# Opening graph by graph, one cross product accumulated in PSUM, head scores of opposite sign, last adds on GpSimd

**Trace summary.** One profiled execution on the slowest core, in us unless ns is written; L12 is line 12 of the kernel. 1 busy time (PEld: TensorE's weight loads), 2 busy tenths in 40 slices (PEclk: granted clock), 3 DMA queues, 4 the chain that ended last, 5 costly groups with the idle time before them and its releaser, 6 DMA issues.

```text
span 388.4 us, 6611 instructions; the slowest of 8 cores (384.2 to 388.4 us)
## 1 busy us (share of the span) xinstructions
PE 369.9 (95%) x2264; PEld 329.2 (85%) x2264; DVE 302.4 (78%) x1006; ACT 167.9 (43%) x377; POOL 111.5 (29%) x195
## 2 busy tenths in 40 slices
PE   5899999999999999998999999999999989998975
PEld 5898898898898898895897897897896868888975
DVE  4679899889768688999567797896997966568832
ACT  2523443352350432353456214344325477687830
POOL 3300770851831972923910100000001280000000
PEclk9899999999999999999999999999999999999985
DMA  7998911001003001101000023000000000000101
GB/s 179 305 245 243 175 61 60 3 2 61 1 2 121 2 1 62 61 2 61 2 2 1 2 64 121 0 0 2 0 2 1 0 2 3 21 22 23 42 20 41
DMA packets 9616, 19.55 MB, mean 50 GB/s; under 512 B 1648, under 2 KB 6640, under 8 KB 9456
## 3 DMA queue, kind: packets, MB, share of 16 engines
q1 hardware_dynamic: 9584, 19.14, 17.1%
HBM read 17.57 MB, written 1.57 MB: 49 GB/s over the span
## 4 chain that ended last, share of the span: by engine, by line
PE 82%; DVE 8%; ACT 4%; issue 2%; DMA 2%; POOL 1%; SPq 1%; DVEq 0%
PE bank L116 20%; PE bank L118 19%; PE bank L117 19%; PE bank L620 4%; PE bank L412 4%; PE bank L413 4%; PE bank L605 3%; PE bank L346 3%; PE bank L384 2%; DMA raw_weights<-in_weights 2%; ACT h L673 1%; DVE hT L884 1%; PE bank L593 1%; PE bank L528 1%; ACT hT L678 1%
## 5 line engine op out<-in xcount | busy, mean ns | idle before, releaser
L116 PE MATMUL bank<-weights_high,hT 128*128 128x384 f32 x288 | 102.2, 355 | 4.9 <-DVE hT L884 3.0
L118 PE MATMUL bank<-weights_high,hT 128*128 128x384 f32 x288 | 97.6, 339 | 0.0
L117 PE MATMUL bank<-weights_low,hT 128*128 128x384 f32 x288 | 97.6, 339 | 0.0
L116 PEld LDWEIGHTS bank<-weights_high,hT 128*128 128x128 f32 x288 | 55.0, 191 | 6.7 <-DVE hT L884 3.3
L117 PEld LDWEIGHTS bank<-weights_low,hT 128*128 128x128 f32 x288 | 55.1, 191 | 0.9
L118 PEld LDWEIGHTS bank<-weights_high,hT 128*128 128x128 f32 x288 | 54.8, 190 | 0.0
L904 DVE TENSOR_TENSOR proj<-bank,directed_bias 128x384 f32<-128x384 f32 x72 | 38.9, 551 | 15.3 <-PE bank L118 15.3
L116 PE MATMUL bank<-hT,weights_high 128*128 128x512 f32 x108 | 43.3, 401 | 0.9 <-DVE hT L884 0.4
L118 PE MATMUL bank<-hT,weights_low 128*128 128x512 f32 x108 | 42.1, 390 | 0.0
L117 PE MATMUL bank<-hT,weights_high 128*128 128x512 f32 x108 | 42.1, 390 | 0.0
L884 DVE SCALAR_TENSOR_TENSOR hT<-bank,hT 128x384 fp32r<-128x384 f32 x48 | 24.7, 550 | 12.0 <-ACT hT L678 12.0
(11 more groups left out here) (123 smaller groups left out, 775.4 us busy)
## 6 DMA issues: line engine op xcount, KB each, us to landing
raw_weights<-in_weights SPq DMA_DIRECT2D x17, 576.0 KB, 5.3
out<-features SPq DMA_DIRECT2D x8, 192.0 KB, 1.9
directed_bias<-in_directed_bias SPq DMA_DIRECT2D x1, 1152.0 KB, 16.5
features<-in_x SPq DMA_DIRECT2D x4, 192.0 KB, 3.7
features<-in_x SPq DMA_DIRECT2D x1, 768.0 KB, 13.0
raw_weights<-in_weights SPq DMA_DIRECT2D x3, 192.0 KB, 6.2
directed_bias<-in_directed_bias SPq DMA_DIRECT2D x3, 192.0 KB, 9.5
directed_gamma<-in_directed_gamma SPq DMA_DIRECT2D x1, 576.0 KB, 10.1
```

The source lines that it names most:

```text
L116: pe.matmul(out, left[0], right[0], start=start, stop=False)
L117: pe.matmul(out, left[0], right[1], start=False, stop=False)
L118: return pe.matmul(out, left[1], right[0], start=False, stop=stop)
```

**Old kernel.**

| what | value |
|---|---|
| time, median of 3 runs | 389.71 us (389.41 to 389.95) |
| the profiled execution | 390.17 us, span 388.4 us (cores 384.2 to 388.4) |
| TensorE matmul busy | 369.9 us, 95% |
| VectorE busy | 302.4 us, 78% |
| ScalarE busy | 167.9 us, 43% |
| GpSimd busy | 111.5 us, 29% |
| chain that ended last | PE 82%, DVE 8%, ACT 4%, issue 2%, DMA 2% |
| TensorE 8 to 10 us | busy 0.00 of 2.00 us |
| TensorE 12 to 14 us | busy 2.00 of 2.00 us, granted clock 0.50 |
| TensorE 16 to 18 us | busy 2.00 of 2.00 us, granted clock 1.00 |
| TensorE 365 to 380 us | busy 12.43 of 15.00 us, granted clock 0.86 |
| TensorE 380 to 388.4 us | busy 4.63 of 8.40 us, granted clock 0.50 |
| hole in TensorE's work | 369.98 to 371.26 us |
| last adds of the attention on VectorE | 8, mean 559 ns |
| bias adds of the attention on GpSimd | 8, mean 1012 ns |

**Reference program.**

```python
def directed(h, adj):
    a = softmax(h @ h.T / sqrt(384))
    delta = a * adj
    attn = delta / (delta.sum(-1) + 1e-10)
    ctx = triu(attn, 1) @ hl + diag(attn) * hs + tril(attn, -1) @ hr   # hl, hs, hr = h @ W.T + b
    return relu(layernorm(ctx) * g + beta)

def attention(h, adj):                       # 12 heads of 32
    s = q @ k.T / sqrt(32) + beta * adj
    s = where(adj > 0, s, -9e15)
    return softmax(s) @ v
```

**Patch.** Opening: the fourth state is loaded behind the first matrix. Statistics, reciprocal deviation and norm of the first step go graph by graph instead of in pairs. The low part of the second weight chunk moves from GpSimd to VectorE. 7 instead of 10 warming matmuls run first, and 2 and 1 more stand behind the first two transpositions. The fourth transposition stands behind the second projection.

```diff
-            for g in range(GROUP):
+            for g in range(GROUP - 1):
+                load_first_states(g)
             for c in range(CHUNKS):
                 sp.dma_start(raw[:, first_chunk(c)], weights[:, first_chunk(c)]).then_inc(first_raw_in[c], 16)
+            load_first_states(GROUP - 1)
...
-WARM_UP = 10
+WARM_UP = 7
...
+            def keep_clock(count):
+                for _ in range(count):
+                    pe.matmul(dT_bank[:, 0:NODES], ident[:, :], ident[:, :], start=True, stop=True)
...
                 transpose_h(0, 0)
+                keep_clock(2)
                 transpose_h(0, 1)
+                keep_clock(1)
                 project(0, 0, matrices=(0,))
                 transpose_h(0, 2)
+                project(0, 1, matrices=(0,))
                 transpose_h(0, 3)
-                project(0, 1, matrices=(0,))
...
             take_first_high(0)
+            take_hT_high(0, 0)
             take_first_high(1)
-            take_hT_high(0, 0)
+            take_hT_high(0, 1)
             take_first_high(2)
-            take_hT_high(0, 1)
...
-            pre_norm_stats(0, 0)
+            first_stats(0)
+            first_var(0)
+            first_stats(1)
             first_norm(0)
-            pre_norm_stats(0, 1)
+            first_var(1)
+            first_stats(2)
+            first_norm(1)
             take_hT_low(0, 0)
-            dve.wait_ge(high_done, 1)
-            dve.tensor_tensor(w_parts[0][1][:, first_chunk(2)], raw[:, first_chunk(2)],
-                              w_parts[0][0][:, first_chunk(2)].bitcast(F32), ALU.subtract).then_inc(split_done, 1)
+            first_var(2)
+            split_first_low(1)
             take_hT_low(0, 1)
-            first_norm(1)
+            split_first_low(2)
+            first_norm(2)
+            first_stats(3)
+            first_var(3)
+            take_hT_low(0, 2)
+            first_norm(3)
...
-            pre_rstd_of(0, 0)
+            first_rstd(0)
+            first_rstd(1)
             split_first_low(0)
-            split_first_low(1)
-            pre_rstd_of(0, 1)
+            first_rstd(2)
+            first_rstd(3)
```

```diff
-                    at = (g % 2 * 2 + 1) * NODES
-                    into = square_bank[g // 2][:, at:at + NODES]
-                    pe.matmul(into, cross[:, g, :], ident_rounded[:, :], start=True, stop=False)
-                    last = pe.matmul(into, ident_rounded[:, :], cross[:, g, :], start=False, stop=True)
+                    at = g % 2 * 2 * NODES
+                    last = pe.matmul(square_bank[g // 2][:, at:at + NODES], cross[:, g, :], ident_rounded[:, :],
+                                     start=False, stop=True, skip_group_check=True)
...
                     act.activation(cross[:, two, :], both[:, :, 1, :], ACT.Copy).then_inc(cross_ready, 1)
-                    act.activation(e[:, two, :], both[:, :, 0, :], ACT.Copy).then_inc(square_ready, 1)
...
-                    last = dve.tensor_tensor_reduce(e[:, g, :], e[:, g, :], square_bank[g // 2][:, at + NODES:at + 2 * NODES],
+                    last = dve.tensor_tensor_reduce(e[:, g, :], cross[:, g, :].bitcast(F32), square_bank[g // 2][:, at:at + NODES],
```

```diff
+                    if opens:
+                        pre_shift_of(t + 1, 1)
+                    if kind(t + 1) == "D":
+                        for m in lows if t % HALVES else lows[:1]:
+                            split_low(t // HALVES + 1, m)
-                    for m in lows if t % HALVES else lows[:1]:
-                        split_low(t // HALVES + 1, m)
                     find_scales(t)
                     take_projection(t, 3, matrices=(2,))
-                    if opens:
-                        pre_shift_of(t + 1, 1)
...
+                        if n == 3:
+                            for m in lows:
+                                split_low(t // HALVES + 1, m)
```

```diff
-                                                        edge_bias[:, graph(n, g), :], 1.0, LOWEST, ALU.add, ALU.max,
-                                                        head_max[:, g % 2, c, j:j + 1])
-                    last.then_inc(head_max_done, 1)
-                    of_tile = head_max[:, g % 2, :, j]
-                    dve.wait_ge(head_max_done, v * TILES + part + 1)
-                    dve.tensor_scalar(of_tile, of_tile, -1.0, None, ALU.mult).then_inc(heads_ready, 1)
+                                                        minus_edge_bias[:, graph(n, g), :], 1.0, -LOWEST, ALU.add, ALU.min,
+                                                        minus_max[:, g % 2, c, j:j + 1])
+                    last.then_inc(heads_ready, 1)
...
-                                              bias=head_max[:, g % 2, k // ROW_TILES, j:j + 1])
+                                              bias=minus_max[:, g % 2, k // ROW_TILES, j:j + 1], scale=-1.0)
...
+                for n in range(HALVES):
+                    for g in range(GROUP):
+                        if (n, g) != (HALVES - 1, GROUP - 1):
+                            at = features[:, graph(n, g), :]
+                            pool.wait_ge(bias_added, nth(n, g))
+                            pool.wait_ge(head_out_ready, nth(n, g))
+                            pool.tensor_tensor(at, h[:, n, g, :], at, ALU.add).then_inc(y_ready, 1)
```

More of the change, by code:

```diff
@@ L152, in build @@
         side_mask = sb("side_mask", [P, GRAPHS, SIDES, NODES])
-        edge_bias = adjT_t = sb("edge_bias", [P, GRAPHS, NODES])
+        minus_edge_bias = adjT_t = sb("minus_edge_bias", [P, GRAPHS, NODES])
         b_bias = sb("bilinear_bias", [P, BILINEAR, FEATS])
@@ L156, in build @@
         v_bias, qk_bias = sb("v_bias", [P, FEATS]), sb("qk_bias", [P, 2, CHUNKS])
-        q_bias_scaled, edge = sb("q_bias_scaled", [P, CHUNKS]), sb("edge", [P, 1])
+        minus_q_bias, edge, minus_edge = sb("minus_q_bias", [P, CHUNKS]), sb("edge", [P, 1]), sb("minus_edge", [P, 1])
         head_value = sb("head_value", [P, HALVES, GROUP, HEADS, WIDE])
@@ L190, in build @@
             probsT = sb("probsT", [P, 2, ROW_TILES, ROWS, NODES], stack=one_kind)
-            head_max, inv_sum = sb("head_max", [P, 2, ROWS, ROW_TILES], stack=one_kind), sb("inv_sum", [P, 2, HEADS], stack=one_kind)
+            minus_max, inv_sum = sb("minus_max", [P, 2, ROWS, ROW_TILES], stack=one_kind), sb("inv_sum", [P, 2, HEADS], stack=one_kind)
         x_in = [sem(f"x_in_{g}") for g in range(GROUP)]
@@ L200, in build @@
         first_raw_in = [sem(f"first_raw_in_{c}") for c in range(CHUNKS)]
-        first_high_done, first_low_done = sem("first_high_done"), sem("first_low_done")
+        first_high_done, first_low_done = sem("first_high_done"), [sem(f"first_low_done_{c}") for c in range(CHUNKS - 1)]
+        first_var_done, first_rstd_done = sem("first_var_done"), sem("first_rstd_done")
         out_stored = sem("out_stored")
@@ L213, in build @@
         proj_in_psum, proj_ready = sem("proj_in_psum"), sem("proj_ready")
-        cross_in_psum, cross_ready, square_ready = sem("cross_in_psum"), sem("cross_ready"), sem("square_ready")
+        cross_in_psum, cross_ready = sem("cross_in_psum"), sem("cross_ready")
         d_scores_done, max_done, neg_max_done, d_exp_done = (
@@ L238, in build @@
         b_centred = sem("b_centred")
+        minus_edge_ready = sem("minus_edge_ready")
         q_bias_ready, ones_ready, masked_part_done, edge_bias_ready, bias_added = (
@@ L243, in build @@
             sem("qk_in_psum"), sem("qk_ready"), sem("head_value_in_psum"), sem("head_value_ready"))
-        heads_in_psum, head_max_done, heads_ready, head_exp_done = (
-            sem("heads_in_psum"), sem("head_max_done"), sem("heads_ready"), sem("head_exp_done"))
+        heads_in_psum, heads_ready, head_exp_done = sem("heads_in_psum"), sem("heads_ready"), sem("head_exp_done")
         pT_in_psum, pT_ready_act, pT_ready_dve = sem("pT_in_psum"), sem("pT_ready_act"), sem("pT_ready_dve")
-        out_in_psum, inv_sum_done, head_out_ready, y_ready = (
-            sem("out_in_psum"), sem("inv_sum_done"), sem("head_out_ready"), sem("y_ready"))
+        out_in_psum, inv_sum_done, head_out_ready, y_ready, last_y_ready = (
+            sem("out_in_psum"), sem("inv_sum_done"), sem("head_out_ready"), sem("y_ready"), sem("last_y_ready"))
         block = ctx.enter_context(nc.Block())
@@ L303, in load_first_bias, with load_first_states @@
                 sp.dma_start(d_bias[:, 0, m, :], directed_bias[0, m].partition_broadcast(P)).then_inc(first_bias_in[m], 16)
-            for g in range(GROUP):
+            def load_first_states(g):
                 sp.dma_start(features[:, g:g + 1, :], graphs_of(x, g, 1)).then_inc(x_in[g], 16)
+            for g in range(GROUP - 1):
+                load_first_states(g)
             for c in range(CHUNKS):
                 sp.dma_start(raw[:, first_chunk(c)], weights[:, first_chunk(c)]).then_inc(first_raw_in[c], 16)
+            load_first_states(GROUP - 1)
             load_first_bias(0)
@@ L314, in _ @@
```

(74 more changed lines are left out.)

1 line of the change is left out of this document (removed).

**Effect.** Faster: a run takes 1.3% less time than it did.

| | before | after |
|---|---|---|
| time, median | 389.56 us (389.41 to 389.95, 4 runs) | 384.48 us (384.26 to 384.98, 4 runs) |
| ratio | | 0.987 (95% interval 0.9855 to 0.9886) |
| profiled execution | 390.17 us, span 388.4 us | 384.98 us, span 383.2 us |
| TensorE busy, slowest core | 369.9 us | 366.9 us |
| spans of the cores | 384.2 to 388.4 us | 377.2 to 383.2 us |

The kernel is 5.1 us faster, where 7.3 us were forecast; the time lies inside the range.

What follows compares the result with a forecast made beforehand. TensorE was taken to bound the kernel, busy 95% of the span with 82% of the chain. The terms 1.3 + 2.6 + 0.7 + 2.7 = 7.3 us gave 382.4 us, range 379.8 to 385.6 us.

Steps and rivals of the forecast that it cites:

- Opening: Before the first products: an earlier first product, near 9.5 us instead of 10.99 us, keeps 1.3 us of 1.5 us.
- Cross terms: Directed steps: one of two TensorE matmuls per graph goes, 0.11 us x 4 graphs x 6 steps, 2.6 us.
- Shift ahead of the weight split: Earlier shift and later weight split shorten the 1.5 us a transposition waits for ScalarE's h: 0.7 us.
- Attention: Negations and 7 adds leave VectorE; TensorE's waits and the 1.28 us hole at 370 us shrink: 2.7 us with the clock.
- The rival that I named: Opening's products in short starts at half clock, GpSimd's adds slowing VectorE in attention: 390.8 us; chance of slower 0.02.
- two losses of 3 us: 3 us lost in the opening at half clock, 3 us in attention by scores arriving later.

**Why the prediction was right in its direction and wrong in its largest term.**

The main cause of the measured 5.1 us is TensorE work and TensorE idle time removed ahead of the attention. On the median core the first cross matmuls start 2.0 us earlier, the stages from there to the first bilinear step are 1.8 + 1.7 = 3.5 us shorter, and the attention up to its last head scores is 0.8 us shorter, 6.3 us in all. The slowest core, which sets the time, gains 1.5 us instead of 2.0 us in the opening, and its last stretch is 0.5 us longer (25.1 us before, 25.6 us after).

The forecast was 7.3 us. That the time fell inside the stated range is in part luck: the opening and the earlier shift gave 1.2 us more than forecast, which made up for most of the 1.9 us that the attention fell short. The cross terms fell short by 0.4 us, and the slowest core lost another 1.0 us against the median one.

- **Opening, forecast 1.3 us: measured 2.0 us, under-sized.** The first product did start earlier, 9.29 instead of 10.99 us. What I left out of the sum is the clock: before, these products ran 0.32 us apart, now 0.17 us, and there are nine of them ahead of the next transposition. With the old opening put back alone the first cross matmul came 1.9 us later and the kernel took 386.4 us. Which part of the new opening keeps the clock up was not tested, and it does not always do so: in two kernels with this opening, measured for other parts of the change, the clock fell there on two cores and on one of eight, and their first cross matmuls came at 22.5 to 24.6 us instead of 21.6 us. I had also expected the products to wait chunk by chunk for VectorE. They did not: the first waited 0.6 us for GpSimd's low part, the second chunk brought no wait, and the 1.08 us in front of the third on the slowest core go back to that chunk's DMA, since VectorE itself stood idle for 0.85 us there.
- **Cross terms, forecast 2.6 us: measured 2.2 us.** Counting the distance of matmuls on an engine that is busy 95% was the right way. With the two-matmul form back alone the stages grew by 2.2 us and the kernel took 387.6 us. The rest was taken by one wait that I had left out: in one of the six steps TensorE now reaches VectorE's masked scores early and waits 0.6 to 0.7 us for them on every core, where it waited at most 0.2 us before; with the two-matmul form back it waits 0.2 us again. The changed kernel opens the accumulation only once per bank. The Trainium skill, "PSUM — Partial Sum Buffer", in "The four PSUM rules", says that two sums open in one bank at the same rows cannot both begin with the clearing matmul; no run here tries the other flag.
- **Shift ahead of the weight split, forecast 0.7 us: measured 1.2 us, under-sized.** The whole 1.5 us wait for ScalarE's `h` went, and 0.5 us of it came back as a wait for the low part of `hT` ahead of the first mixed product. With the old order alone the wait was 1.6 us and the kernel took 386.4 us.
- **Attention, forecast 2.7 us, measured 0.8 us: this is the step that failed.** I wrote that the 1.28 us hole at 370 us, with the halved clock behind it, should mostly close because VectorE is relieved. The hole is there unchanged (1.29 us at 364.2 us). It is the round trip of one ring bank: VectorE's copy, reciprocal and product, 364.07 to 365.37 us, of which the change removes nothing. The adds that it removes come behind the product, and the negations belong to other pieces. With the old attention put back alone the kernel took 385.4 us, and only the one 0.7 us wait for freed banks came back. With two spare banks for the last outputs, and nothing else, both holes vanished, the clock stayed up to the end of TensorE's work on seven of eight cores, and the kernel took 377.7 us.
- **The slowest core.** I priced the clock behind that hole as a constant. It differs between cores that execute the same program: from the last head scores to the end 21.0 to 25.6 us in one execution. The time is the maximum of eight, so the 377 us of the faster cores brought nothing. One thing stays open. On the median core this stretch fell from 25.0 to 22.9 us. In the profiled executions of the two kernels with the old attention the clock fell behind the first hole on seven of eight cores each, and in four kernels with the new attention on three, three, three and five. So the new attention may make that fall rarer; one execution of each kernel does not show it, and the slowest core gained nothing by it.

The rival that I named, products of the opening at half clock and VectorE slowed by GpSimd's adds, did not appear: in the profiled execution the opening's products ran at full clock on all cores, and while the adds take about 1.0 us each on GpSimd, VectorE's product behind the outputs takes 0.56 us as before and none of its 96 masked reductions in the attention more than 0.292 us, also as before. Two of my numbers were wrong in themselves: the negations are 4 x 0.225 = 0.9 us per graph and not 0.8 us, and two losses of 3 us against the 3.3 us that the cross terms and the shift were to bring give 392.4 us and not 390.8 us.

**What to carry to other kernels.**

A hole of the critical engine closes only if the work removed stands between the event that opens it and the event that ends it; follow the buffer or bank that the waiting piece needs back to its last reader, above all where the profile says only "issue". In the same way, a wait that is put down to one engine may have begun with another or with a DMA: look at what that engine itself waited for. Short holes in TensorE's last microseconds cost more than their length when the clock falls behind them, and with eight cores the unluckiest one counts.

When parts of a change are priced by undoing each, compare the distances between marks of each stage. By these the single undos cost 2.2 (cross terms), 1.9 (opening), 1.2 (order) and 0.8 us (attention), 6.1 us together, against 6.3 us for the whole. In the time they cost 3.1, 1.9, 1.9 and 0.9 us, 7.9 us together against 5.1 us. By the ratios, which compare each with the kernel before beside it, they cost 2.5, 1.4, 1.6 and 0.2 us, 5.7 us together, with intervals of 1 us and more to either side. Time and ratio both hold what the clock took from the unluckiest core, in the opening and in the last stretch.

**What was not expected of the hardware.**

Behind a hole of 1.28 us the granted clock halved on some cores and not on others: at 365.9 us in core 0, 0.4 us after the work had resumed, while core 4 ran through the same hole at full clock. The length of the hole does not decide it alone. All eight cores of the kernel before pass a longer wait near 180 us at full clock, here on its slowest core:

```profile
180.27 1.15 PE L346 MATMUL bank<-ident,h 128*128 128x128 f32 x6 [1.52 <-ACT h L673]
```

All eight of the changed kernel likewise pass one of 1.3 to 1.4 us near 308 us, at the start of the attention. What sets the late holes apart no run here shows. Closing the two of them, 2.6 us together, made the kernel 6.8 us faster.
